# GpSimd's squares and residual sums beside another VectorE operation, one score product ahead of the weighing, the ball's scales one group sooner

## What was changed

Five things move; no operation is added or dropped.

- TensorE: in group 3 the scores of head 1 stand ahead of the first weighing.
- GpSimd: the residual sum of a tile stands behind the four adds of its group, and waits for r of the next group's head 0 (groups 1 and 3) or head 1 (group 2).
- GpSimd: the squares of a batch's tiles 0 and 1 stand there too, in groups 2 and 3.
- VectorE: the sums of these two tiles' squares stand behind u of head 2 in groups 2 and 3 instead of at the end of groups 1 and 2.
- VectorE: the chain that makes the ball's scales (`ball_scales`) is cut from `project_to_ball` in group 1 and stands behind `finish_silu` in group 0.

```diff
@@ body of TensorE
+                if has(1) and g == 3:
+                    scores(i + 1, 1)
                 if has(-1):
                     weigh(i - 1, 0)
-                if has(1):
+                if has(1) and g != 3:
                     scores(i + 1, 1)
                 if has(-1):
                     weigh(i - 1, 1)
@@ body of GpSimd
                 if has(0):
                     add(i, 0)
-                if g > 1 and proj:
-                    square_y(i + 6, g - 2)
                 if g == 0 and has(-1) and has(7):
                     square_y(i + 7, 3)
                 if has(0):
                     add(i, 1)
-                if g > 0 and proj:
-                    residual(i + 7)
                 if has(0):
                     add(i, 2)
                     add(i, 3)
+                if g in (1, 3) and proj:
+                    need(pool, "r_done", 4 * i + 5, alone=True)
+                    residual(i + 7)
+                if g == 3 and proj:
+                    square_y(i + 6, 1)
...
                     split_lows(b, 1, True)
                     split_scalars(b)
+                if g == 2 and proj:
+                    need(pool, "r_done", 4 * i + 6, alone=True)
+                    residual(i + 7)
+                    square_y(i + 6, 0)
                 if has(0):
                     gather_v(i, g)
@@ VectorE
-            def project_to_ball(b, before):
+            def ball_scales(b):
...
                 link(nc.vector.tensor_tensor(q, q, RAD2.rearrange("p (h e) -> p h e", e=2).unsqueeze(2).to_broadcast([P, NH // 2, QT, 2]),
                                              ALU.mult))
+
+            def project_to_ball(b, before):
+
                 need(dve, "split_chain", b * 7)
@@ prologue of VectorE
                 norm_newton(0)
+                ball_scales(0)
                 project_to_ball(0, None)
@@ body of VectorE
                 if has(-6):
                     finish_silu(i - 6)
+                if g == 0 and pre:
+                    ball_scales(b)
                 if has(1):
                     front(2)
                     head_u(i + 1, 2)
+                if g > 1 and proj:
+                    sum_squares(i + 6, g - 2)
                 if g == 3 and proj:
                     copy_x_turned(i + 7)
...
                 if has(-5):
                     stats_a(i - 5)
-                if g > 0 and proj:
-                    sum_squares(last, 3 if g == 3 else g - 1)
+                if g == 3 and proj:
+                    sum_squares(last, 3)
```

## The computation

```python
def hyperbolic_project(x):            # to the ball
    norm = norm_of(x, axis=-1)        # per row and head
    return x * (tanh(sqrt_c * norm) / (sqrt_c * norm + EPS))

q, k, v = (hyperbolic_project(shape(query @ W.T + b)) for W, b in ...)
q = q * sigmoid(radial_weights)
dist2 = q_norm2 + k_norm2_t - 2.0 * qk
denom = maximum((1 - q_norm2) * (1 - k_norm2_t), EPS)
dist = arccosh(maximum(1 + 2 * dist2 / denom, 1 + EPS)) / (sqrt_c + EPS)
attn = softmax(-dist / sqrt(HEAD_DIM))
out = (attn @ v) @ Wo.T + bo + query @ Wb.T + bb
x = layernorm(x + out)
```

## Baseline

| | |
|---|---|
| median of the runs | 1677.26 us |
| the profiled execution | 1676.69 us |
| its span | 1674.9 us |
| TensorE (PE) busy | 1097.2 us, 66% |
| VectorE (DVE) busy | 1299.8 us, 78% |
| ScalarE (ACT) busy | 1149.0 us, 69% |
| GpSimd (POOL) busy | 472.3 us, 28% |
| mean granted clock of TensorE | 0.729 |

### Profiler output for the unedited kernel

One profiled execution on the slowest core, in us unless ns is written; L12 is line 12 of the kernel. 1 busy time (PEld: TensorE's weight loads), 2 busy tenths in 40 slices (PEclk: granted clock), 3 DMA queues, 4 the chain that ended last, 5 costly groups with the idle time before them and its releaser, 6 DMA issues. The chain is left out here.

```text
span 1674.9 us, 12901 instructions
## 1 busy us (share of the span) xinstructions
PE 1097.2 (66%) x3638; PEld 478.0 (29%) x3638; DVE 1299.8 (78%) x2234; ACT 1149.0 (69%) x876; POOL 472.3 (28%) x460
## 2 busy tenths in 40 slices
PE   2245556666657766776676657665218988889897
PEld 1001112222223222222222222223114453454544
DVE  5887779899889899899989977834776868878611
ACT  1499989899999999999999999982103333233221
POOL 3224223214114114212411310101553534524400
PEclk8566676667666766666676667676658989999999
DMA  1678897887889779878897888670000000000000
GB/s 42 163 160 198 176 185 170 187 178 161 184 177 189 159 174 190 182 155 177 181 188 152 189 182 179 138 183 0 0 0 1 0 0 13 0 13 0 1 13 13
DMA packets 107077, 194.96 MB, mean 116 GB/s; under 512 B 74080, under 2 KB 85088, under 8 KB 86496
## 3 DMA queue, kind: packets, MB, share of 16 engines
q0 software_dynamic: 18432, 134.23, 39.2%
q1 hardware_dynamic: 88544, 59.55, 15.3%
HBM read 40.39 MB, written 2.36 MB: 26 GB/s over the span
## 5 line engine op out<-in xcount | busy, mean ns | idle before, releaser
L1348 DVE SCALAR_TENSOR_TENSOR u<-scores,u 128x1024 f32<-128x1024 f32 x256 | 301.2, 1218 | 60.6 <-PE scores L442 58.1
L454 PE MATMUL bc_pv<-w,v_group 128*9 128x512 f32 x1024 | 265.8, 668 | 56.4 <-ACT w L807 56.4
L1329 DVE TENSOR_SCALAR u<-recip_q_bc,recip_k 128x512 f32<-128x512 f32 x512 | 218.5, 489 | 37.1 <-DMA v<-u 31.0
L442 PE MATMUL scores<-op_qk 64*128 64x512 bf16 x512 | 184.2, 479 | 95.0 <-DVE u L1348 84.8
L807 ACT ACTIVATE w<-w,curvature_sb 128x2048 f32<-128x2048 f32 x128 | 245.8, 1991 | 0.4
L801 ACT ACTIVATE w<-v 128x2048 f32<-128x2048 f32 x128 | 234.9, 1899 | 1.2 <-DMA v<-u 0.8
L676 PE MATMUL scores<-u,qk_rows 128*128 128x512 f32 x512 | 221.5, 594 | 0.0
L1069 POOL DMA_DIRECT2D v<-u x128 | 113.1, 902 | 295.0 <-ACT u L782 223.1
L1357 DVE SCALAR_TENSOR_TENSOR v<-u 128x2048 f32<-128x2048 f32 x64 | 155.9, 2440 | 0.0
L785 ACT ACTIVATE v<-v 128x2048 f32<-128x2048 f32 x64 | 120.2, 1900 | 32.2 <-DVE v L1357 32.2
L676 PEld LDWEIGHTS scores<-u,qk_rows 128*128 128x128 f32 x512 | 97.9, 191 | 124.3 <-issue 122.7
(11 more groups left out here) (268 smaller groups left out, 1892.0 us busy)
## 6 DMA issues: line engine op xcount, KB each, us to landing
v<-u POOLq DMA_DIRECT2D x128, 1024.0 KB, 10.4
recip_q_bc<-recip_q_rows SPq DMA_DIRECT2D x32, 1024.0 KB, 5.4
op_qk<-qk_rows SPq DMA_TRANSPOSE x128, 4.7
qk_rows<-in_h SPq DMA_DIRECT2D x2, 1024.0 KB
out_x<-x_res SPq DMA_DIRECT2D x8, 256.0 KB, 2.2
x_in<-in_x SPq DMA_DIRECT2D x24, 64.0 KB, 3.4
qk_rows<-in_w SPq DMA_DIRECT2D x3, 256.0 KB
u<-in_x SPq DMA_DIRECT2D x8, 64.0 KB, 2.1
```

The source lines that it names most:

```text
L442: ins = nc.tensor.matmul(SC[half][:, c, :], OP[64 * e:64 * e + 64, p, 1, kt * P:(kt + 1) * P], OP[64 * e:64 * e + 64, p, 0, :], start=True ...
L454: ins = nc.tensor.matmul(BCPV[32 * j:32 * j + HD + 1, :], VG[:, kt, j, :], W[:, j, kt * SEQ:(kt + 1) * SEQ], start=(kt == 0), stop=(kt == ...
L1329: ins = nc.vector.tensor_scalar(U[:, j, kt * SEQ:(kt + 1) * SEQ], RAS[:, j, :], rb, 1.0 / EPS, ALU.mult, ALU.min)
L1348: nc.vector.scalar_tensor_tensor(u, SC[half][:].rearrange("p a b -> p (a b)"), 0.0, u, ALU.max, ALU.mult).then_inc(S["u_done"], 1)
```

## Measured

Change in run time: +3.6%.

| | before | after |
|---|---|---|
| median of four runs | 1677.24 us | 1738.37 us |
| range of the runs | 1674.47 to 1680.08 | 1727.75 to 1749.49 |
| ratio, 95% interval | | 1.0365 [1.0291, 1.0440] |
| the profiled execution | 1676.69 us | 1732.97 us |
| its span | 1674.9 us | 1730.7 us |

What follows compares the result with a forecast made beforehand. ScalarE's waits for `bc_pv` (34.6 us) and `v` (25.5 us) bound the run; per batch 1.5 + 1.3 + 0.4 - 1.0 - 1.6 = 0.6 us, about 4 us over seven batches, giving 1673.5 us (1665 to 1680).

Steps and rivals of the forecast that it cites:

- ScalarE ... stops in two places ... Only what shortens these two waits can shorten the run.: Steady part: ScalarE waits for `bc_pv` before a logarithm (34.6 us) and for `v` before its root (25.5 us).
- The chain enters group 0, costs up to 1.8 us, part of it swallowed.: Group 0, v of head 3: 0.6 us slack becomes a wait, up to 1.8 us lost, partly swallowed by the `bc_pv` wait.
- The chain leaves group 1 and gives back 1.5 us at most.: Group 1: the scales' 2.4 us leave, but u 1 soon waits for scores, so at most 1.5 us is gained.
- GpSimd's square and residual leave the side of v.: v of head 3 in two groups a batch: 2.94 us beside them, 2.28 without, so 0.65 us gained in each.
- Scores 1 first leaves only 0.4 us.: Group 3: a 3.85 us wait goes, but VectorE then waits for scores 2 behind both weighings; some 0.4 us is left.
- The strongest way to the other side, 1683 us.: Scales delay group 0's roots by 1.8 us, group 1 gains little: 0.8 us lost per batch; slower by over 0.2% given 0.18.

## Review

### Why the prediction was wrong

The prediction gave 1673.5 us (1665 to 1680); the kernel took 1738.37, against 1677.24 before. The main cause of the loss is that the chain of the ball's scales, moved one group sooner on VectorE, pushes SyncE's two transposing DMAs (the pair) into GpSimd's first accumulating DMA (the add) of the next group. Both then crawl: in five of the eight batches of four groups the add took 18.4 to 20.6 us instead of 7 to 10, and VectorE's next r stood waiting some 10 us for it. With the chain alone put back the kernel took 1668.27 us; with the chain alone moved it took 1727.59. Keeping the chain where the change put it and letting the first add wait for the transposes gave 1694.62, and issuing the transposes ahead of the load before them gave 1683.10. The last two change nothing in VectorE's order and take 44 and 55 of the 61 us away, so the collision is shown as the cause, not only argued.

The steps of the prediction, one by one:

- *"ScalarE ... stops in two places ... Only what shortens these two waits can shorten the run."* Fair for a gain: with the chain put back and the other moves kept, these two waits, between 160 and 1100 us, fell by 12.6 us together (v 25.5 to 11.8, `bc_pv` 34.6 to 35.7) and the span of the profiled executions by 13.3. But the list of what binds left out DMA. VectorE's r already waited for the accumulating DMA for 31.0 us before the change, a row of the same page; after it, for 87.8.
- *The chain enters group 0, costs up to 1.8 us, part of it swallowed.* The size was right: group 0 grew from 31.7 to 33.3 us. The step that failed is that the cost was looked for only in the roots of v. Behind r of head 3 hangs SyncE's load of the reciprocals, and behind that its transposes; the prediction never asked what else r of head 3 releases. Those 2.3 us took the distance from the first transpose to the add from 3.5 to 1.2 us, and the two transfers collided, a term that the sum had at nothing: 44 and 55 us came back when the two were kept apart.
- *The chain leaves group 1 and gives back 1.5 us at most.* No run shows it. With the chain in group 0 and the transposes out of the way, group 1 took 33.6 us; with the chain in group 1 it took 33.5. In the former the add took some 12 us instead of 7 to 10, which may hide a small gain. The sum had the chain's move at 0.1 us lost a batch (1.5 gained, 1.6 lost). With the transposes issued sooner the kernel took 14.8 us more than with the chain put back (1683.10 against 1668.27), 2.1 us for each of seven batches, so a loss of this size stays beside the collision; what is left of the adds' slowness is in it too.
- *GpSimd's square and residual leave the side of v.* Right: the mean v went from 2440 to 2337 ns, 6.6 us of VectorE's time over 64 of them; the prediction had about 9 for the seven batches.
- *Scores 1 first leaves only 0.4 us.* Perhaps too small. With the chain back in group 1, group 3 took 33.0 us instead of 34.8, and VectorE waited 38.1 us for scores instead of 58.1. The scores' move was not run apart from GpSimd's, so how the 1.8 us divide stays open. All the moves but the chain's gained 9 us (0.9964 [0.9942, 0.9985]), more than the 4 us forecast for the whole.
- *The strongest way to the other side, 1683 us.* It was worked out from delays on engines alone: 0.8 us lost in each of seven batches. It is where the kernel ended with the transposes issued sooner (1683.10), that is with the collision mostly gone, but the nearness of the two figures is luck: the other moves gained 9 us where the sum had 0.7 us a batch for them (1.3 + 0.4 - 1.0), and the chain cost 14.8. With the collision the loss, 61.1 us, is some ten times the 5.7 us that this way allowed.

Why the two DMAs hurt each other that much can be read from the traces' packet records. GpSimd's queue has few long ones: an add is 128 packets of 8,192 B, 0.63 us each (median). The transposes have many short ones: 512 packets of 256 B each, 32 for each of 16 DMA engines. When the first packet of the add started, 4.0 to 4.2 us after its issue in the five batches, 419 to 540 packets of the pair were still to come, 26 to 34 for each engine; before the change at most 52 were. Totals of the DMA view from 650 to 664 us of the kernel after (packets, MB, share of 16 engines) show what followed:

```profile
q0 software_dynamic: 348, 2.53, 89.0%
q1 hardware_dynamic: 346, 0.08, 9.6%
```

The two queues (q0 GpSimd's, q1 SyncE's) went on one packet for one packet, however long each was. The Trainium skill (DMA: Bandwidth & Descriptors, section "Queues, rings and completion order") says that each DMA engine goes round the queues for which it has work and drains a whole packet of one before it turns to the next. The trace agrees, with 348 packets against 346. An estimate from the trace alone: 26 to 34 short packets, each behind a long one of 0.63 us, take 16 to 21 us; the last of them ended 15 to 17 us after the add's first packet started.

The add suffers in another way, since a short packet takes only some 0.06 us (9.6% of 16 engines over 14 us, by 346). In each of the five batches 2 to 11 of its long packets took 2.2 to 11.5 us instead of 0.63. They started 4.3 to 4.5 us after its issue, among the transposes' packets, and the add landed 4.7 to 5.3 us after the last of them ended. With the chain alone moved such packets took up to 14.2 us, and the first adds of group 1 up to 23.8 us. In the kernel before, with the chain put back, with the add made to wait and with the transposes issued sooner, no packet of GpSimd's queue took over 1.9 us. So a few packets that stand still make the add late, while other engines go on to later adds: from 648 to 664 us GpSimd's queue moved 2.89 MB, over twice an add's 1,024 KB, before the first add landed. Later the engines' share fell (busy time of each engine by stretch; the last two columns are the DMA share and GB/s):

```profile
648.00:656.00 8.00, 3.09 (x7) 1.10 (x7) 4.74 (x11) 6.87 (x6) 2.32 (x3) 0.50 1.09 177
656.00:664.00 8.00, 0.00 (x0) 0.00 (x0) 0.03 (x1) 6.10 (x4) 0.00 (x0) 0.50 1.08 203
664.00:672.00 8.00, 6.11 (x22) 3.27 (x24) 8.00 (x13) 0.49 (x1) 0.45 (x1) 0.54 0.64 133
```

Stragglers, then, and not a want of bandwidth. Why these packets stand still, and on which DMA engines, stays open. The second row also shows the price: from 656 to 664 us TensorE, VectorE and GpSimd all stand still.

### What to carry to other kernels

Before moving work on an engine, list all that the instructions behind it release, the DMAs of other queues first, and compare the distances between transfers of different queues, not only the slack of the engines. A delay of 2.3 us that looks harmless on VectorE can put two transfers on top of each other, and then costs 8 us a time. If the wait for a DMA grows, look at its time from issue to landing beside what other queues issued just before; a wait that keeps the two apart, or another order of issue, can be the cheaper kernel.

### What the runs showed of the hardware

- Two transposing DMAs from SyncE with 3.5 and 2.3 us of lead over a 1,024 KB accumulating DMA landed 5.6 and 4.8 us after their issue, and the add 9.7 us after its own. With 1.2 and -0.1 us of lead the transposes took 10.7 and 21.9 us and the add 19.9. A lead of 2.2 and 0.6 us, in one batch of the kernel after, was still harmless (add 9.0 us): the fall is steep.
- In all five slow batches the second transpose was issued 0.1 us behind the add; in the first batch both were, by 0.1 and 1.3 us, and there the second transpose took 26.7 us and the add 11.8, without a packet of over 2 us.
- Beside short packets of another queue, single packets of 8,192 B took 2.2 to 14.2 us instead of 0.63, in ten batches of two kernels and in none of the other four kernels.
- With the transposes landed first, the same add took 7.0 to 7.7 us.
- The runs of the kernels with the collision spread over 22 us (1727.75 to 1749.49) and 38 us (1708.89 to 1746.99), against 6 us of the kernel before (1673.90 to 1679.92 in 16 runs).
